# Turning softmax probabilities in one VectorE operation, with ScalarE placing the blocks, and rotating one group of queries on VectorE

## What was changed

VectorE turns a half's probabilities with one transpose on 128 partitions into a new tile `turned`, and ScalarE copies the four 32-partition blocks into `p_bd` (`spread_p`). In the last half of the last group ScalarE copies two blocks and VectorE turns the other two straight into `p_bd`. VectorE rotates the queries of group 1 as it does all others, so `take_q` and `multiply_q` go. In the loop, the rotation of the first half's queries moves behind the softmax of the second half; the order before the loop changes too.

```diff
+        turned = sb("turned", [P, 2, TILES_H * PER_GROUP, STEPS])
...
@@ -421,9 +419,7 @@
                 at = QK1_AT if isinstance(j, int) and j == 1 else QK_AT
                 for pair in range(2):
 
-                    if isinstance(j, int) and (j, half, pair) == (1, 1, 1):
-                        pe.wait_ge(q_taken, 1)
-                    elif half == 1 or (isinstance(j, int) and j == 1):
+                    if half == 1 or (isinstance(j, int) and j == 1):
                         pe.wait_ge(qk_products, j * 4 + (2 * half + pair - 1))
                     for part in range(2):
                         for k in range(KC):
@@ -466,7 +462,9 @@
 
             def attend(g, half):
 
-                pe.wait_ge(prob_turned, g * 2 + (half + 1))
+                pe.wait_ge(prob_spread, g * 2 + (half + 1))
+                if isinstance(g, int) and (g, half) == (GROUPS - 1, 1):
+                    pe.wait_ge(last_spread, 1)
                 if half == 0:
                     pe.wait_ge(v_ready, g * 4 + 4)
                 for hp in range(HP):
@@ -502,7 +500,6 @@
                 attend(g, 1)
                 if scores:
                     pe.wait_ge(qk_products, g * 4 + 8)
-                    pe.wait_ge(q_taken, 2)
                 project_o(g, HALF_FIRST if scores else CHUNK_FIRST)
                 if scores:
                     score(g + 1, 1)
@@ -695,11 +692,14 @@
                     act.wait_ge(v_projected, j * 4 + (n + 1))
                     nc.scalar.copy(v_s[:, 2 * n:2 * n + 2, :], ps_o[:, n % 2, :]).then_inc(v_ready, 1)
 
-            def take_q(half):
-
-                act.wait_ge(qk_projected, 4 + 2 * half + 2)
-                nc.scalar.copy(q_raw.rearrange("p a b t -> p (a b t)"), ps_qk[:, 2:4, :].rearrange("p a c -> p (a c)"))\
-                    .then_inc(q_taken, 1)
+            def spread_p(g, half, blocks=range(TILE_B)):
+
+                act.wait_ge(prob_turned, g * 2 + (half + 1))
+                for b in blocks:
+                    part = slice(STEPS * b, STEPS * (b + 1))
+                    last = nc.scalar.copy(p_bd[part, half, :, STEPS * b:STEPS * (b + 1)], turned[part, half, :, :])
+                if b == blocks[-1] and (b == TILE_B - 1 or (isinstance(g, int) and g == GROUPS - 1)):
+                    last.then_inc(prob_spread, 1)
 
             early, late = range(PER_GROUP // 2), range(PER_GROUP // 2, PER_GROUP)
 
@@ -713,13 +713,17 @@
                 if scores:
                     exponent(g + 1, 0)
                     spread_k(g + 1, 1, late)
+                    spread_p(g + 1, 0)
                     if projections:
                         exponent(g + 1, 1)
-                        take_v(g + 1)
+                        for n in range(TILES // 2):
+                            take_v(g + 1, range(n, n + 1))
+                            spread_p(g + 1, 1, range(n, n + 1))
                     else:
                         take_v(g + 1, range(2))
                         exponent(g + 1, 1)
                         take_v(g + 1, range(2, 4))
+                        spread_p(g + 1, 1, range(TILE_B // 2))
                 if projections:
                     spread_k(g + 2, 0, range(PER_GROUP))
 
@@ -727,13 +731,14 @@
             take_v(0, range(2))
             spread_k(0, 0, range(PER_GROUP))
             take_v(0, range(2, 4))
+            exponent(0, 0)
             spread_k(0, 1, range(PER_GROUP))
-            exponent(0, 0)
-            take_q(0)
-            spread_k(1, 0, range(PER_GROUP))
+            act.wait_ge(pool_set, 1)
+            spread_p(0, 0)
+            spread_k(1, 0, early)
             exponent(0, 1)
-            act.wait_ge(q_multiplied, 1)
-            take_q(1)
+            spread_k(1, 0, late)
+            spread_p(0, 1)
             with act.Fori(0, GROUPS - 2) as g:
                 group(g)
             group(GROUPS - 2, projections=False)
@@ -862,7 +867,7 @@
                 nc.vector.tensor_tensor(into[:, 1, 0], src[:, 1], over(neg, BH), ALU.mult)
 
                 nc.vector.tensor_tensor(into[:, 1, 1], src[:, 0], over(sin, BH), ALU.mult)\
-                    .then_inc(qk_products, 2 if isinstance(j, int) and j == 1 else 1)
+                    .then_inc(qk_products, 1)
 
             rows = TILES_H * PER_GROUP
 
@@ -877,8 +882,6 @@
                 nc.vector.tensor_reduce(stats[:, half, 0, :], scores(half), AX.X, ALU.max).then_inc(max_ready, 1)
                 dve.wait_ge(max_ready, g * 2 + (half + 1))
                 nc.vector.tensor_tensor(soft[:, half, :, :], scores(half), wide(0, half), ALU.subtract).then_inc(shifted, 1)
-
-            dve.wait_ge(pool_set, 1)
 
             def normalize(g, half):
                 dve.wait_ge(exp_ready, g * 2 + (half + 1))
@@ -892,10 +895,12 @@
             def turn_probs(g, half):
                 dve.wait_ge(prob_ready, g * 2 + (half + 1))
 
-                for b in range(TILE_B):
-                    part = slice(STEPS * b, STEPS * (b + 1))
-                    last = nc.vector.transpose(p_bd[part, half, :, STEPS * b:STEPS * (b + 1)], soft[part, half, :, :])
-                last.then_inc(prob_turned, 1)
+                nc.vector.transpose(turned[:, half, :, :], soft[:, half, :, :]).then_inc(prob_turned, 1)
+                if isinstance(g, int) and (g, half) == (GROUPS - 1, 1):
+                    for b in range(TILE_B // 2, TILE_B):
+                        part = slice(STEPS * b, STEPS * (b + 1))
+                        last = nc.vector.transpose(p_bd[part, half, :, STEPS * b:STEPS * (b + 1)], soft[part, half, :, :])
+                    last.then_inc(last_spread, 1)
 
             def softmax_back(g, half):
                 normalize(g, half)
@@ -943,9 +948,9 @@
                     spread_conv(0)
                 if projections:
                     rotate(g + 2, 0, 0)
-                    rotate(g + 2, 0, 1)
                 softmax_back(g + 1, 1)
                 if projections:
+                    rotate(g + 2, 0, 1)
                     rotate(g + 2, 1, 0)
                     rotate(g + 2, 1, 1)
 
@@ -955,11 +960,13 @@
                 for pair in range(2):
                     rotate(0, half, pair)
             softmax_front(0, 0)
+            softmax_back(0, 0)
             rotate(1, 0, 0)
-            softmax_back(0, 0)
+            rotate(1, 0, 1)
             softmax_front(0, 1)
             rotate(1, 1, 0)
             softmax_back(0, 1)
+            rotate(1, 1, 1)
             with dve.Fori(0, GROUPS - 2) as g:
                 group(g)
             group(GROUPS - 2, projections=False)
@@ -1151,17 +1158,6 @@
                 for pair in range(2):
                     add_products(j, half, pair)
 
-            def multiply_q(half):
-
-                pool.wait_ge(q_taken, half + 1)
-                pool.wait_ge(qk_rotated, 4 + 2 * half)
-                cos, sin, neg = rot[3:6]
-                into = prods[:, 1, :, :].rearrange("p n (a b t) -> p n a b t", a=2, b=BH)
-                nc.gpsimd.tensor_tensor(into[:, 0].rearrange("p a b t -> p (a b) t"), q_raw.rearrange("p a b t -> p (a b) t"),
-                                        over(cos, 2 * BH), ALU.mult)
-                nc.gpsimd.tensor_tensor(into[:, 1, 0], q_raw[:, 1], over(neg, BH), ALU.mult)
-                nc.gpsimd.tensor_tensor(into[:, 1, 1], q_raw[:, 0], over(sin, BH), ALU.mult).then_inc(q_multiplied, 1)
-
             def split_qk(j, order):
 
                 pool.wait_ge(qk_loaded, (j - 1) * 16)
@@ -1194,14 +1190,8 @@
             products(0, 0)
             products(0, 1)
             split_qk(2, SPLITS + 1)
-            add_products(1, 0, 0)
-            multiply_q(0)
-            pool.wait_ge(q_multiplied, 1)
-            add_products(1, 0, 1)
-            add_products(1, 1, 0)
-            multiply_q(1)
-            pool.wait_ge(q_multiplied, 2)
-            add_products(1, 1, 1)
+            products(1, 0)
+            products(1, 1)
             with pool.Fori(0, GROUPS - 3) as g:
                 group(g, g * 3 + (SPLITS + 1))
             group(GROUPS - 3, 3 * (GROUPS - 3) + SPLITS + 1, last=True)
```

More of the change, by code:

```diff
@@ L162, in block_kernel @@
             .rearrange("p (g t) -> p g t", g=CH_GROUPS)
-        q_raw = w_gru[:, :, :, :, :].rearrange("p a k c g -> p (a k c g)")[:, CH_GROUPS * STEPS:CH_GROUPS * STEPS + TOKENS]\
-            .rearrange("p (a b t) -> p a b t", a=2, b=BH)
         conv_w = xT[:, :, :, :].rearrange("p k t b -> p (k t b)")[:, 0:CH_GROUPS * STEPS].bitcast(F16)\
@@ L263, in block_kernel @@
         prob_turned = sem("prob_turned")
+        prob_spread = sem("prob_spread")
+        last_spread = sem("last_spread")
         attended = sem("attended")
@@ L273, in block_kernel @@
         conv_bd_act = sem("conv_bd_act")
-        q_taken = sem("q_taken")
-        q_multiplied = sem("q_multiplied")
         x_turned = sem("x_turned")
```

## What the kernel has to compute

```python
q, k = apply_rope(q, k, pos, pos)          # q*cos + rotate_half(q)*sin
s = jnp.einsum('bhqd,bhkd->bhqk', q, k) * scale
s = jnp.where(qi >= ki, s, -jnp.inf)
a = jax.nn.softmax(s, axis=-1)
out = jnp.einsum('bhqk,bhkd->bhqd', a, v)  # then @ Wo + bo
```

## The kernel as it stood

| | |
|---|---|
| median of 3 runs | 429.93 us (429.44 to 430.23) |
| the profiled execution | 427.81 us, span 426.0 us |
| mean granted TensorE clock | 0.974 of full |
| busy TensorE (matmuls) | 378.4 us, 89% |
| busy VectorE | 331.9 us, 78% |
| busy ScalarE | 211.1 us, 50% |
| busy GpSimd | 234.4 us, 55% |

### Its profile

One profiled execution on the slowest core, in us unless ns is written; L12 is line 12 of the kernel. 1 busy time (PEld: TensorE's weight loads), 2 busy tenths in 40 slices (PEclk: granted clock), 3 DMA queues, 4 the chain that ended last, 5 costly groups with the idle time before them and its releaser, 6 DMA issues.

```text
span 426.0 us, 14035 instructions
## 1 busy us (share of the span) xinstructions
PE 378.4 (89%) x5664; PEld 272.6 (64%) x5664; DVE 331.9 (78%) x690; ACT 211.1 (50%) x377; POOL 234.4 (55%) x185
## 2 busy tenths in 40 slices
PE   8777788889979999999999999999967259999995
PEld 4555577666545665666666656666654257888884
DVE  2444444448799999999999999999997657888786
ACT  2346666647574372561652725716534545443432
POOL 9435666666999659488598595896960000000000
PEclk9999999999999999999999999999998767999999
DMA  8930000020100102002012020010000000000000
GB/s 294 418 125 0 0 2 0 0 71 31 27 27 2 51 0 74 25 0 98 0 32 67 0 74 25 0 49 0 3 0 2 0 2 2 2 26 1 25 25 25
DMA packets 5974, 17.06 MB, mean 40 GB/s; under 512 B 960, under 2 KB 2368, under 8 KB 5568
## 3 DMA queue, kind: packets, MB, share of 16 engines
q1 hardware_dynamic: 5808, 16.49, 11.0%
q10 hardware_dynamic: 144, 0.26, 0.2%
HBM read 15.70 MB, written 1.05 MB: 39 GB/s over the span
## 4 chain that ended last, share of the span: by engine, by line
PE 66%; DVE 19%; ACT 8%; issue 3%; DMA 2%; POOL 0%; SPq 0%; DVEq 0%; POOLq 0%
PE ps_qk L353 9%; PE ps_qk L354 8%; PE ps_qk L355 8%; PE ps_o L478 7%; PE ps_s L462 6%; PE ps_o L376 5%; PE ps_o L353 5%; PE ps_o L355 4%; PE ps_o L354 4%; PE ps_s L353 3%; PE ps_s L354 3%; PE ps_s L355 3%; DVE p_bd L897 2%; ACT hs_hi L751 2%; DVE hs_lo L977 2%
## 5 line engine op out<-in xcount | busy, mean ns | idle before, releaser
L1137 POOL TENSOR_TENSOR arena<-arena 128x1024 f32<-128x1024 f32 x32 | 75.3, 2364 | 42.1 <-DVE arena L864 42.0
L679 ACT COPY k_bd<-arena 32x1024 f32<-32x1024 f32 x64 | 66.8, 1044 | 7.1 <-POOL arena L1137 6.3
L353 PE MATMUL ps_qk<-hs_hi,w_lo 128*128 128x512 f16 (+2 forms) x184 | 53.2, 315 | 0.9 <-POOL hs_lo L1115 0.9
L354 PE MATMUL ps_qk<-hs_lo,w_hi 128*128 128x512 f16 (+2 forms) x184 | 53.0, 314 | 0.0
L355 PE MATMUL ps_qk<-hs_hi,w_hi 128*128 128x512 f16 (+2 forms) x184 | 52.9, 314 | 0.0
L897 DVE STREAM_TRANSPOSE p_bd<-soft 32x512 f32<-32x512 f32 x64 | 44.9, 702 | 1.0
L860 DVE TENSOR_TENSOR arena<-ps_qk,tab 128x1024 f32<-128x1024 f32 x30 | 36.5, 1218 | 6.9 <-PE ps_qk L355 6.9
L478 PE MATMUL ps_o<-p_bd,v_s 128*64 128x128 f32 x512 | 32.9, 284 | 8.1 <-DVE o_lo L908 7.4
L478 PEld LDWEIGHTS ps_o<-p_bd,v_s 128*64 128x64 f32 x512 | 29.1, 142 | 13.0 <-DVE p_bd L897 5.5
L696 ACT COPY v_s<-ps_o 128x512 f32<-128x512 f32 x32 | 18.7, 585 | 36.4 <-PE ps_o L355 36.4
L376 PE MATMUL ps_o<-w_gru,stateT 128*32 128x128 f32 x512 | 20.6, 278 | 17.7 <-DVE stateT L845 17.3
(11 more groups left out here) (139 smaller groups left out, 999.9 us busy)
## 6 DMA issues: line engine op xcount, KB each, us to landing
raw_qk<-w_qk_dram SPq DMA_DIRECT2D x6, 512.0 KB, 3.3
arena<-w_first_dram SPq DMA_DIRECT2D x1, 2520.0 KB, 14.9
arena<-w_first_dram SPq DMA_DIRECT2D x1, 2100.0 KB, 19.4
raw_v<-w_v_dram SPq DMA_DIRECT2D x7, 256.0 KB, 2.6
raw_o<-w_o_dram SPq DMA_DIRECT2D x7, 256.0 KB, 2.7
w_gru<-w_conv_dram SPq DMA_DIRECT2D x1, 1024.0 KB, 4.9
out_dram<-arena SPq DMA_DIRECT2D x4, 256.0 KB, 2.2
w_gru<-w_ih_dram SPq DMA_DIRECT2D x1, 768.0 KB, 5.7
```

The source lines that it names most:

```text
L353: pe.matmul(ps, a_lo, b_hi, start=first, stop=False)
L354: pe.matmul(ps, a_hi, b_lo, start=False, stop=False)
L679: last = nc.scalar.copy(k_bd[rows, :, half * BH:(half + 1) * BH, h, :], k_s[rows, :, half * BH:(half + 1) * BH, :])
L1137: nc.gpsimd.tensor_tensor(into, both[:, 0], both[:, 1], ALU.add).then_inc(qk_rotated, 1)
```

## Measured

Faster: a run takes 1.5% less time than it did.

The changed kernel takes 422.48 us (median of 4 runs, 421.67 to 424.57) against 429.69 us for the kernel before (4 runs, 428.22 to 430.23). The ratio is 0.9845, 95% interval 0.980 to 0.989: faster by about 7 us, outside the forecast range of 425.4 to 429.2 us. The profiled execution took 421.67 us, with a span of 419.9 us against 426.0.

The account below looks back on a forecast made before the run. TensorE was taken to bound the loop, so the gain came only at the end of attention: 1.5 us softmax start, 0.7 turn, 0.4 clock, in sum 2.6 us, from 429.93 to 427.3 us, range 425.4 to 429.2.

Parts of the forecast that it names:

- the start: Before the loop: attending group 0's second half would start at about 128.4 us against 128.45, no change.
- the loop gains nothing: Six loop rounds: TensorE is the bound, so 4.3 us off VectorE and 4.6 us onto ScalarE per group gain nothing.
- The feared hold-up by ScalarE's copies: Loop: block copies delay TensorE's value projection and key spreading by 0.4 to 0.6 us a round; about 431 us, slower 0.08.
- the duration of the turn: Turning a half: one 128-partition transpose takes 0.70 us, as on 32 partitions; ScalarE's block copy takes 0.57 us.
- the place where the gain begins: End of attention: the last half's softmax starts at about 309.0 instead of 310.53 us, a gain of 1.5 us.
- the rest of the end was only shifted: From last softmax to last attend: attend starts 2.2 us earlier, from softmax start and turn alone; ScalarE's chain follows.
- the clock: Last half's attend, 3.41 us against 1.97 before the loop: a shorter wait gives back 0.4 of 1.4 us.
- the last half's own turn: End of attention: the last half's turn takes three VectorE operations instead of four, 0.7 us less.

## Review

### Why the prediction was wrong

The change made the kernel about 7 us faster (429.69 to 422.48 us), and 2.6 us were forecast, with 425.4 us as the low end of the range.

**Main cause.** The gain lies in the hand-over from the last group's first half to its second, and most of it isn't the turn itself. Turning the first half in one operation put VectorE 1.56 us further ahead, 2.12 us with what the start gave. Its first copy of convolution weights (32x4096, 16-bit) then no longer fell behind a like copy of GpSimd's. Where the two overlapped, VectorE's took 4.34 us and ended 1.07 us after GpSimd's; in the changed kernel it took 1.20 us. TensorE's idle time ahead of the last attend fell from 5.33 to 1.02 us, its clock stayed at the upper level, and that attend took 1.97 instead of 3.41 us. With this one of the sixteen turns made in the kernel before, and nothing else, it took 424.04 us against 429.44. With this one undone in the changed kernel, it took 428.47 us.

**Right: the loop gains nothing.** The prediction held that TensorE bounds the loop, and that neither VectorE's relief nor ScalarE's added copies would show. A group took 28.56 us before and after, though VectorE lost 4.4 us of work in a 29 us stretch and ScalarE gained 4.9 us. The feared hold-up by ScalarE's copies, the way to a slower time, didn't come.

**Right: the duration of the turn, and the place where the gain begins.** A turn on 128 partitions took 0.71 us (0.70 forecast) and a block copy 0.62 us (0.57 forecast). The gain was to come at the end of attention, where the last half's softmax would start as soon as its scores were done. It started 1.56 us earlier (1.5 forecast) beyond what the start had given.

**Nearly right: the start.** No change was forecast for the attend of group 0's second half (put before the loop; in TensorE's program it is in the first loop round), as ScalarE was to end its block copies at about 127 us. It ended them at 126.5 us (124.01 + 2.50), and the attend started 0.56 us earlier (127.89 against 128.45 us).

**Wrong, the step that failed: the rest of the end was only shifted.** The sum of 2.6 us took every operation between the last half's softmax and its attend at its old duration. The convolution copy was one of them, and its 4.34 us weren't its own: it cost 1.20 us once clear of GpSimd. With GpSimd's copy held back until VectorE's was done, and no other change, the copy took 1.20 us, TensorE's wait fell by 3.14 us, and the kernel took 425.99 us against 429.44. In the changed kernel the copy's shortening by 3.14 us was worth 2.40 us on the path, as 0.67 us of it went into waiting for ScalarE's exponential. The sum had this term at nothing. The sign of it stood in the trace of before: the same line copies the same size twice, once in 4.34 us and once in 1.22 us, which a look at single durations and not at their mean (2.78 us) would have shown.

**Wrong in size: the clock.** Part of 1.4 us, 0.4, was put down for the granted clock; all 1.44 us came. With idle products filling TensorE's wait in the kernel before, that attend went from 3.41 to 1.97 us and the kernel from 429.44 to 427.96 us, so the cost is the clock's. In the profiled executions the clock stayed up behind waits of 1.53 us (the one turn alone) and 1.02 us (the changed kernel), while with GpSimd's copy held back 2.19 us were left and the attend took 3.54 us. Those are single executions, and waits of 2.03 to 2.58 us near the start of the groups left the clock up in some and not in others, so no length of wait is shown to decide it.

**Too much: the last half's own turn.** 0.7 us were forecast for three operations instead of four, and 0.24 us came. ScalarE forms the output's 16-bit head and VectorE then its remainder, the tail; the head now waits behind ScalarE's two block copies, and VectorE idles 0.47 us for it.

**What stays open.** The traces differ by 6.1 us and the medians by 7.2. Executions of one kernel spread over 1.4 to 3.5 us, and a fall of the clock near the start of the groups, seen in some traces, is one part of that. The mean granted clock of each execution points the same way: the nine runs of the kernel before at 0.966 to 0.972 have a median of 430.51 us, the nine at 0.974 to 0.976 one of 429.15 us. The two profiled executions, 427.81 and 421.67 us, are quick ones for their kernels. Without a trace of each execution it stays open how often that fall hits either kernel, and whether part of the 7.2 us is that it hits the changed one less often.

### What to carry to other kernels

Before an operation on the path goes into a sum at its old duration, look at each occurrence of its line: a copy that takes 4.3 us once and 1.2 us elsewhere may be waiting inside its bar, as here, where moving it by 1.56 us took another 2.13 us off it. Relief for an engine that wasn't the bound paid here only at the seams, where the bound engine waited for it: one of sixteen turns carried 5.4 us. And where a wait ahead of TensorE is cut, count whether the clock comes back with it.

### What the runs showed of the hardware

- VectorE's 32x4096 16-bit copy and a GpSimd instruction didn't run side by side, and the profile shows the waiting as busy time. The copy ended 1.07 us after GpSimd's instruction in four traces (4.34, 4.34, 4.35 and, behind the split, 2.21 us long), and took 1.20 us in the two where it didn't have to wait. Twice GpSimd paid: 2.24 us for a split of 1.16, and 4.40 us for a copy of 3.59 that began 0.94 us before VectorE's ended. The split writes another tile than the copies, so a shared destination isn't the cause. The Trainium skill, "SBUF — State Buffer", section "Who interferes with whom", says that the two engines share a pair of ports, that a copy of VectorE can take it whole, and that the other engine "fully blocks"; these durations agree.
- Who waits isn't read off the starts that the profile gives: twice GpSimd's split is shown 0.02 us ahead of VectorE's copy, and once VectorE waited (2.21 us), once GpSimd (2.24 us). Whether "Whoever issues first gets the shared pair" holds (the Trainium skill, "SBUF — State Buffer", section "Who interferes with whom") can't be told at that distance. Little hung on it: had the copy taken 2.21 us in the changed kernel too, the sum would, by an estimate from these rows, have started about 0.3 us later, since it waited 0.67 us for the exponential anyway.
- With 512 columns a transpose took VectorE nearly the same on 32 and on 128 partitions: 702 and 711 ns. Other column counts weren't compared.
- Like waits of TensorE have unlike effects on its clock. After 2.58 us of waiting near the start, the changed kernel's clock stayed at 1.00 (its attend took 1.97 us). With one half undone, after the same 2.58 us, it fell to 0.79 and the attend took 2.59 us. After 2.04 us in the kernel before, and 2.03 us with the idle products, it stayed up; after 2.03 us with GpSimd's copy held back it fell. The clock in that last trace, by windows (window, length, TensorE busy, granted clock):

```profile
127.00:131.00 4.00, 1.97 (x32) 0.90 0.02 4
131.00:135.00 4.00, 4.00 (x19) 0.68 0.00 0
135.00:139.00 4.00, 4.00 (x75) 1.00 0.00 0
```

  The next scores then started 2.29 us later than in the trace of before (137.92 against 135.63 us), 0.66 us of which it had at the attend already: such a fall cost 1.6 us in this execution.
